# Bias transfers of a two-layer graph kernel: in the support stage, or one per tile of the first aggregation

**Profile.** The page is one execution under the profiler, slowest core; times in us unless marked ns, Lnnn a source line. Parts: engine busy times, 40 slices in busy tenths (PEclk is TensorE's granted clock), DMA queues, the critical chain, the costliest instruction groups (busy, mean ns, idle before and its releaser), DMA issues.

```text
span 573.5 us, 9562 instructions
## 1 busy us (share of the span) xinstructions
PE 568.7 (99%) x3096; PEld 494.9 (86%) x3096; DVE 374.4 (65%) x495; ACT 285.2 (50%) x861; POOL 69.1 (12%) x72
## 2 busy tenths in 40 slices
PE   8999999999999999999999999999999999999997
PEld 7888888888888888888888888888889999999997
DVE  6888756565565546975645435539599686868762
ACT  4577797677677673433231521226835433333330
POOL 0433411112113111000000000000100110111000
PEclk9999999999999999999999999999999999999999
DMA  8997989756766558799976666721737769987721
GB/s 227 240 214 152 243 263 283 205 164 214 199 164 219 146 180 187 186 235 226 230 199 189 197 188 199 203 75 73 177 99 218 152 204 283 249 215 191 221 52 37
DMA packets 85391, 108.95 MB, mean 190 GB/s; under 512 B 6512, under 2 KB 55664, under 8 KB 83056
## 3 DMA queue, kind: packets, MB, share of 16 engines
q1 hardware_dynamic: 78960, 96.62, 60.3%
q0 software_dynamic: 6112, 11.54, 12.1%
q10 hardware_dynamic: 288, 0.39, 0.2%
HBM read 87.56 MB, written 20.97 MB: 189 GB/s over the span
## 4 chain that ended last, share of the span: by engine, by line
PE 98%; DMA 1%; SPq 0%; ACT 0%; issue 0%; DVE 0%
PE acc L435 30%; PE acc L436 30%; PE acc L437 30%; PE acc L454 7%; PE acc L473 1%; PE acc L444 1%; DMA nat<-in_L_gnn_weight_dram 1%; SPq L254 0%; PE acc L566 0%; ACT blk_hi L699 0%; DVE res L1265 0%
## 5 line engine op out<-in xcount | busy, mean ns | idle before, releaser
L435 PE MATMUL acc<-act_hi,blk_hi 128*128 128x512 f32 (+2 forms) x768 | 275.1, 358 | 0.0
L437 PE MATMUL acc<-act_hi,blk_lo 128*128 128x512 f32 (+2 forms) x768 | 275.0, 358 | 0.0
L436 PE MATMUL acc<-act_lo,blk_hi 128*128 128x512 f32 (+2 forms) x768 | 275.0, 358 | 0.0
L941 DVE TENSOR_TENSOR blk_lo<-tr,blk_hi 128x1024 fp32r<-128x1024 f32 (+2 forms) x79 | 114.3, 1448 | 78.0 <-ACT blk_hi L759 55.3
L437 PEld LDWEIGHTS acc<-act_hi,blk_lo 128*128 128x128 f32 x768 | 145.1, 189 | 21.4
L435 PEld LDWEIGHTS acc<-act_hi,blk_hi 128*128 128x128 f32 x768 | 145.1, 189 | 21.3
L436 PEld LDWEIGHTS acc<-act_lo,blk_hi 128*128 128x128 f32 x768 | 145.1, 189 | 21.0
L676 ACT ACTIVATE blk_hi<-tr 128x128 fp32r<-128x128 f32 x256 | 75.3, 296 | 39.2 <-issue 18.7
L759 ACT CAST blk_hi<-tr 128x1024 fp32r<-128x1024 f32 x32 | 33.7, 1052 | 111.7 <-PE acc L437 98.3
L852 ACT CAST blk_hi<-tr 128x1024 fp32r<-128x1024 f32 x29 | 30.1, 1050 | 41.7 <-PE acc L437 30.9
L676 ACT ACTIVATION_READ_ACCUMULATOR blk_hi<-tr 128x1 f32 x256 | 47.9, 187 | 0.0
(11 more groups left out here) (114 smaller groups left out, 579.1 us busy)
## 6 DMA issues: line engine op xcount, KB each, us to landing
tr<-adj_t_blocks SPq DMA_DIRECT2D x50, 512.0 KB, 5.3
nat<-in_adj_dram SPq DMA_DIRECT2D x64, 256.0 KB, 5.6
adj_t_blocks<-tr SPq DMA_DIRECT2D x16, 1024.0 KB, 3.9
nat<-in_adj_dram SPq DMA_DIRECT2D x128, 128.0 KB, 3.1
late<-adj_t_blocks SPq DMA_DIRECT2D x10, 512.0 KB, 7.4
res<-in_L_gnn_bias_dram POOLq DMA_DIRECT2D x16, 256.0 KB, 10.1
out_dram<-res SPq DMA_DIRECT2D x62, 64.0 KB, 4.3
spare<-adj_t_blocks SPq DMA_DIRECT2D x7, 512.0 KB, 7.5
```

The source lines that it names most:

```text
L435: nc.tensor.matmul(dst, w[0], a[0], start=first, stop=False)
L436: nc.tensor.matmul(dst, w[0], a[1], start=False, stop=False)
L437: return nc.tensor.matmul(dst, w[1], a[0], start=False, stop=last)
L941: nc.vector.tensor_tensor(lo, raw, hi.bitcast(fp32), ALU.subtract).then_inc(s_blo, 1)
```

**Timings so far.**

| | before |
|---|---|
| time, median of 3 runs | 575.12 us (575.05 to 575.91) |
| time of the profiled execution | 575.32 us |
| its span | 573.5 us |
| TensorE matmul busy | 568.7 us (99%) |
| VectorE / ScalarE / GpSimd busy | 374.4 / 285.2 / 69.1 us |
| chain that ended last | TensorE 98%, DMA 1% |
| TensorE's waits in the table of waits | 1.1 us for VectorE's first tile of ones, 0.5 us for ScalarE's first weight part |
| bias transfers issued on GpSimd | 14.6 to 53.7 us, 859 to 1909 ns each |
| first aggregate taken | 69.3 us |

**Task.**

```python
h = relu(layernorm(x))
x = x + (adj @ (h @ weight) + bias)          # first layer: support, then first aggregation
h = relu(layernorm(x))
a = (adj + adj.T) * 0.5 + eye                # second layer
deg = a.sum(axis=1)
dinv = where(deg > 0, deg ** -0.5, 0)
x = x + (adj @ (dinv[:, None] * a * dinv[None, :])) @ h
```

**Modification.** The bias of a tile gets a semaphore of its own. GpSimd builds the mask first, waits for the last normalised tile, and issues the biases of tiles 0 and 1. After the column sum of tile t it issues the bias of tile t+2; the loop over tiles is unrolled. VectorE waits for a tile's bias just before that tile's aggregate is taken.

```diff
-        s_xb = [sem(f"s_x_plus_bias{j}") for j in range(4)]
+        s_xb = [sem(f"s_x_plus_bias{t}") for t in range(NT)]
...
-            def add_bias(t0, n):
-                for t in range(t0, t0 + n):
-                    pool.dma_start(res[:, t, :], bias.rearrange("(a n) -> a n", a=1).broadcast_to([P, D]),
-                                   accum_op=ALU.add).then_inc(s_xb[t // 4], 16)
-
-            for t in range(0, NT, 4):
-                pool.wait_ge(s_h, t + 4)
-                add_bias(t, 4)
+            def add_bias(t):
+                pool.dma_start(res[:, t, :], bias.rearrange("(a n) -> a n", a=1).broadcast_to([P, D]),
+                               accum_op=ALU.add).then_inc(s_xb[t], 16)
...
             pool.wait_ge(s_cinit, 1)
-            with pool.Fori(0, NT // 2) as i:
-                add_cols(2 * i, 0)
-                add_cols(2 * i + 1, 1)
+            pool.wait_ge(s_h, NT)
+            add_bias(0)
+            add_bias(1)
+            for t in range(NT):
+                add_cols(t, t % 2)
+                if t + 2 < NT:
+                    add_bias(t + 2)
...
             def take_x1(t, par, n):
                 dve.wait_ge(s_acc, t + 1)
+                dve.wait_ge(s_xb[t], 16)
...
             transpose_rows(2, 0, 1)
-            for j in range(4):
-                dve.wait_ge(s_xb[j], 16 * 4)
```

**Forecast.** TensorE was taken to bound the kernel where the change acts. With 0 us out and bias traffic in, the sum was 0 to 0.3 us more; the forecast was 575.2 us, range 574.6 to 576.6.

**After the run.** Change in run time: +0.19%.

The changed kernel took 576.44 us (median of 14 runs, 575.70 to 577.84) against 575.17 us for the kernel before (14 runs, 574.72 to 576.66): 1.27 us more, ratio 1.0019 with a 95% interval of 1.0011 to 1.0026 (the two medians alone give 1.0022). The profiled execution took 576.55 us with a span of 574.8 us. The change is a small loss.

The account below looks back on a forecast made before the run.

Parts of the forecast that it names:

- the prediction's sum: Whole kernel: 0 us out in the support stage, bias traffic beside adjacency loads in; 0 to 0.3 us more.
- its slower way: Near 85 us: accumulating transfers delay adjacency loads by 3 us or more, TensorE waits once or twice; about 577.2 us.
- the transfers which leave the support stage win nothing there: Support stage: TensorE was not waiting for VectorE, ScalarE or the loads, so what goes out is 0 us.
- the biases themselves come in time: Aggregation: landing 10.1 us after issue is covered; tile 4's is needed about 36 us later, the first two just in time.
- the one tight place: Near 85 us: VectorE awaits tile 4's adjacency rows, then finishes tile 3's low part about 1.4 us before its aggregation starts.
- the 1.4 us predicted: Margin from tile 3's low part ending at 89.55 us to the aggregation wanting it at about 90.9 us.
- the transfer's mean engine time: A 256 KB bias transfer among tile 4's adjacency loads: about 1.6 us of all engines.
- The strongest way to be slower: Near 85 us: accumulating transfers hold up adjacency loads beyond their share, 3 us or more; about 577.2 us.

**Why the prediction was right about the place and the direction, and too low on the size.**

The main cause: the 256 KB bias transfer of tile 4, issued at 76.9 us on GpSimd's queue, shares the DMA engines with the adjacency rows of tile 4, issued at 76.85 us on SyncE's. The slowest part of these rows lands 8.9 us after its issue instead of 6.8. VectorE starts on them 2.25 us later (87.32 against 85.07 us), finishes the low part of tile 3 behind them at 91.81 instead of 89.55 us, and TensorE, which wants it at about 90.9 us, stops once for 0.9 us and starts its next tile about 1.1 us late. With that one transfer narrowed from 256 KB to 4 KB, together with tile 3's, the kernel took 575.41 us without a stop; with tile 3's moved away and tile 4's left, it took 576.44 us and stopped again; with tile 4's alone moved away, 575.77 us, and its profiled execution did not stop. The loss is 1.27 us in the medians (ratio 1.0019, interval 1.0011 to 1.0026). The range of 574.6 to 576.6 us held the 576.44, but partly by luck: the prediction's sum ended 0.3 us up, at about 575.4, and its slower way gave 577.2, so no term of it led to the time measured.

One number decides over all the kernels run: the time from VectorE's take of aggregate 1 into the residual to its start on the rows of tile 4. From that start the transpose and the low part need 4.49 us; the aggregation of a tile lasts 10.88 us (takes at 80.11 and 90.99 us before), and VectorE's take starts 0.20 us after TensorE's first product of the next tile (90.99 against 90.79 us). So up to 10.88 - 0.20 - 4.49 = 6.2 us TensorE does not notice.

| bias transfers | take of aggregate 1 to start on rows of tile 4, us | TensorE's wait, us | ratio (95%) |
|---|---|---|---|
| all in the support stage (before) | 85.07 - 80.11 = 4.96 | none | 1 |
| one per tile (the change) | 87.32 - 80.25 = 7.07 | 0.9 | 1.0019 (1.0011 to 1.0026) |
| tiles 0 to 7 in the support stage | 86.03 - 81.24 = 4.79 | none | 0.9996 (0.9988 to 1.0005) |
| only tiles 3 and 4 late | 87.27 - 79.37 = 7.90 | 1.7 | 1.0034 (1.0021 to 1.0047) |
| tiles 3 and 4 with 8 of 512 columns | 85.45 - 80.26 = 5.19 | none | 1.0005 (0.9996 to 1.0013) |
| tile 4 moved away from its rows | 85.58 - 79.85 = 5.73 | none | 1.0008 (0.9999 to 1.0017) |
| tile 3 moved, tile 4 left | 87.20 - 79.53 = 7.67 | 1.5 | 1.0017 (1.0008 to 1.0025) |

In the three kernels above 6.2 us TensorE waits, in the four below it does not, and the wait is what lies above 6.2 us. From the take of aggregate 1 to that of aggregate 15, the last, it took 153.4 us in each of the four and 154.5, 155.4 and 155.1 us in the other three: in these executions nothing but the one stop cost time in the aggregation. The second and third columns are of one execution each; the times of the change alone spread from 575.70 to 577.84 us, and with tile 4 moved away from its rows the profiled execution was the fastest of eleven (575.01 us, median 575.77).

Point by point:

- That the transfers which leave the support stage win nothing there was right. The DMA share there fell from 0.94 to 0.62, TensorE stayed busy for 48.00 of 48.00 us, and the first aggregate was taken at 69.37 us against 69.33.
- That the biases themselves come in time was right. They land 7.3 us after their issue (median; 10.8 at the most), and VectorE's table of waits has no wait for one: its taking of aggregates waited for TensorE alone.
- That the one tight place is the low part of tile 3, behind the rows of tile 4, was right: it is the only place in the aggregation where TensorE waits. The margin was a little less than the 1.4 us predicted: TensorE's first product for tile 3 starts at 90.79 us in the kernel before, 1.24 us after the low part ends at 89.55. With the first eight transfers put back the kernel took 575.30 us, so the other eight, where VectorE waits about 3.7 us for TensorE before every take but the last, show no cost.
- The delay was mis-sized. The prediction set the transfer's mean engine time, 1.6 us, against the margin of 1.4 us, for 0 to 0.3 us of loss. That engine time was about right: from 76.5 to 87.5 us the software queue, with 0.26 MB, took 15.5% of the engines, 1.7 us. But the rows came 2.1 us later after their issue (the other 0.15 us of the 2.25 were there when they were issued), 2.7 us with tile 4's transfer alone (7.67 against 4.96) and 2.9 us with tiles 3 and 4 late (7.90). A transfer's engine time was taken as a bound on how long it can hold up another, and it is not one here.
- The strongest way to be slower, that the accumulating transfers hold up the loads by more than their share, was what happened, at 2.1 us and with one stop; the 577.2 us given for it stood for 3 us or more.

The Trainium skill, page "DMA: Bandwidth & Descriptors", section "Issuing engines are not separate DMA queues", says that transfers started by the scalar, sync or gpsimd engine run on the same 16 DMA engines and interleave. The trace agrees: the slowest of the loads on SyncE's queue landed 8.9 us after its issue with 256 KB on GpSimd's queue beside it, 6.8 us without them, and 7.1 us when they were 4 KB.

What stays open: where the 0.5 to 1.3 us between the engine time (1.6 us) and the delay (2.1 to 2.9 us) come from. It may be the order in which the two queues take turns, or the store of tile 3 and the rows of tile 5, which are issued in the same stretch; no run takes these apart. Tile 3's transfer, with tile 4's moved away, delays the rows of tile 4 by 0.8 us (5.73 against 4.96), inside the margin. Whether it costs time in some executions is open: that kernel's median was 0.5 us above the kernel before, with an interval that holds 1.

**What to carry to other kernels.**

A transfer moved off a busy stretch wins nothing where TensorE was not waiting for that stretch, and it can lose where it lands beside a load that has little margin: look for the load that ends a wait of an in-order engine, and follow what stands behind it to the next need of the bottleneck. Compare that margin with more than the moved transfer's own engine time (here the load came 1.3 to 1.8 times that late), and if it is short, move the one transfer: here one of sixteen made TensorE stop.

**What the runs showed of the hardware.**

Accumulating transfers are all that GpSimd put on the software queue, the biases and, in the second layer, blocks of the kept matrix, and here they are dear in engine time: 12.2% of 574.8 us for 11.54 MB is 6.1 us of all sixteen engines per MB, against 62.0% for 96.62 MB, 3.7 us per MB, on SyncE's queue (both from the changed kernel's page). Whether the adding or the queue makes them dear, no run takes apart. And issuing them costs GpSimd little: 0.87 us each where one is issued alone, whether it carries 256 KB or 4 KB.
